# Softmax denominators of three batches per half: from a DVE reciprocal out of PSUM to an ACT copy and a POOL pow

## The diff under test

The reciprocals of the first three batches of a half are no longer taken by DVE. ACT copies the denominators from PSUM into the tile that held the reciprocals, after the copy of the product, and POOL raises them to the power -1, with a column of -1.0 broadcast as the exponent, then waits for itself and multiplies as before. The matmuls that write the denominators' bank again now wait for ACT's copy. The last batch of a half keeps its DVE reciprocals.

```diff
@@ scalar (ACT)
                     nc.scalar.activation(pv[:, :], bank[0][:, :], ACT.Copy).then_inc(s_pv, 1)
+                    if b > 1:
+                        act.wait_ge(s_alo, i * ON + b - 1)
+                    nc.scalar.activation(nrm[:, b % 2, :], bank[1 + b % 2][:, :], ACT.Copy).then_inc(s_den, 1)
@@ gpsimd (POOL)
+            nc.gpsimd.memset(minus[:, :], -1.0).then_inc(s_minus, 1)
+            pool.wait_ge(s_minus, 1)
@@
                 def normalise(b):
                     pool.wait_ge(s_pv, i * (NB - 1) + b + 1)
-                    pool.wait_ge(s_rec, i * 16 + 4 * b + 4)
+                    pool.wait_ge(s_den, i * (NB - 1) + b + 1)
+                    nc.gpsimd.tensor_tensor(nrm[:, b % 2, :], nrm[:, b % 2, :], minus[:, 0:1].broadcast_to([P, T]),
+                                            ALU.pow).then_inc(s_rcp, 1)
+                    pool.wait_ge(s_rcp, i * (NB - 1) + b + 1)
                     nc.gpsimd.tensor_tensor(nrm[:, b % 2, :], pv[:, :], nrm[:, b % 2, :], ALU.mult).then_inc(s_on, 1)
@@ vector (DVE)
                     if j == 0:
                         dve.wait_ge(s_pused, i * 8 + 2 * b + 2)
-                        if b >= 2:
-
-                            dve.wait_ge(s_alo, i * ON + b - 1)
+                        dve.wait_ge(s_alo, i * ON + b - 1)
@@
-                todo = [(b, j) for b in range(NB - 1) for j in range(GROUPS)]
                 for n in range(FIRST, len(ORDER)):
                     read(n)
-                    if n in RECIPROCALS_AT:
-                        reciprocal(*todo.pop(0))
-                for b, j in todo:
-                    reciprocal(b, j)
                 b = NB - 1
                 for j in range(GROUPS):
                     reciprocal(b, j)
-                    dve.wait_ge(s_rec, i * 16 + 4 * b + j + 1)
+                    dve.wait_ge(s_rec, i * 4 + j + 1)
@@ tensor (PE), values(b, c)
                     if c == 0 and b > 1:
-                        pe.wait_ge(s_rec, i * 16 + 4 * b - 4)
+                        pe.wait_ge(s_den, i * (NB - 1) + b - 1)
```

More of the change, by code:

```diff
@@ L51 @@
 SPLIT_AT = 2
-RECIPROCALS_AT = (28, 29, 30, 31)
 WARM = (3, 2, 2, 6, 8, 10)
@@ L82, in adaln_attn_ffn @@
         maskf = sb("maskf", [P, 2, S], F32)
+        minus = sb("minus", [P, 1], F32)
         ones2 = sb("ones2", [P, 2, 32], F32)
@@ L246, in adaln_attn_ffn @@
         s_rec = sem("s_rec")
+        s_den = sem("s_den")
+        s_minus = sem("s_minus")
+        s_rcp = sem("s_rcp")
         s_vtr = sem("s_vtr")
```

## The computation

```python
scores = jnp.einsum('bhqd,bhkd->bhqk', q, k) / math.sqrt(HEAD_DIM)
final = jnp.where(allowed, scores, NEG)
attn = jax.nn.softmax(final, axis=-1)
out = jnp.einsum('bhqk,bhkd->bhqd', attn, v)
return out @ wo.T
```

## Baseline

| | before |
|---|---|
| median of 2 runs | 433.12 us (428.81 to 437.43) |
| profiled execution, its time | 431.14 us |
| profiled execution, its span | 429.4 us |
| PE busy | 383.6 us (89%) |
| DVE busy | 241.6 us (56%) |
| ACT busy | 189.5 us (44%) |
| POOL busy | 154.8 us (36%) |
| share of the chain that ended last: PE / DVE / DMA / POOL / ACT | 78% / 6% / 5% / 4% / 2% |

### Profiler output for the unedited kernel

How to read it: one execution, slowest core, us unless ns; L and a number is a source line. 1 busy time by engine, 2 the same in 40 slices (tenths; PEclk the granted TensorE clock), 3 DMA queues, 4 the chain that set the end, 5 groups by cost and what they waited for, 6 DMA issues and landing times.

```text
span 429.4 us, 5066 instructions
## 1 busy us (share of the span) xinstructions
PE 383.6 (89%) x1809; PEld 264.7 (62%) x1809; DVE 241.6 (56%) x363; ACT 189.5 (44%) x305; POOL 154.8 (36%) x152
## 2 busy tenths in 40 slices
PE   0698978987898999999999998888899999999894
PEld 0597633322377788887889864232247878888682
DVE  0327764454663658999150677356443256999515
ACT  1745832424463336675034383234433036667210
POOL 2303773436765002325033173245568100333400
PEclk9999995888999999999999999688899999999999
DMA  7930543000221543437056154000052024343002
GB/s 245 390 132 2 215 167 128 1 3 2 98 77 57 221 153 116 147 106 253 11 147 245 40 210 157 14 3 2 1 198 98 2 98 120 126 146 102 23 0 98
DMA packets 20698, 46.72 MB, mean 109 GB/s; under 512 B 2626, under 2 KB 8642, under 8 KB 19266
## 3 DMA queue, kind: packets, MB, share of 16 engines
q1 hardware_dynamic: 19666, 46.06, 30.9%
q10 hardware_dynamic: 1008, 0.35, 0.3%
HBM read 36.31 MB, written 2.10 MB: 89 GB/s over the span
## 4 chain that ended last, share of the span: by engine, by line
PE 78%; DVE 6%; DMA 5%; POOL 4%; ACT 2%; issue 2%; SPq 1%; ACTq 1%; DVEq 0%
PE bank L1092 9%; PE bank L1091 9%; PE bank L911 7%; PE bank L889 5%; PE bank L958 5%; PE bank L981 5%; PE bank L890 5%; PE bank L891 5%; PE bank L996 4%; PE bank L1121 4%; PE bank L1122 4%; DMA arena<-shift 4%; PE bank L999 4%; PE bank L896 3%; PE bank L1096 2%
## 5 line engine op out<-in xcount | busy, mean ns | idle before, releaser
L1091 PE MATMUL bank<-arena,wf 128*128 128x512 f32 x176 | 68.5, 389 | 0.0
L1092 PE MATMUL bank<-arena,wf 128*128 128x512 f32 x176 | 68.5, 389 | 0.0
L733 DVE TENSOR_REDUCE mx<-bank 128x4 f32<-128x512 f32 x64 | 42.2, 685 | 41.8 <-PE bank L958 41.8
L501 ACT ACTIVATE slots<-bank 128x512 f32<-128x512 f32 x64 | 37.2, 596 | 58.6 <-PE bank L999 36.3
L637 POOL TENSOR_SCALAR_AFFINE_SELECT slots<-slots 128x512 f32<-128x512 f32 x64 | 39.7, 633 | 57.3 <-ACT slots L501 57.0
L981 PE MATMUL bank<-arena,k 64*128 64x512 f32 x64 | 34.3, 550 | 15.4 <-DMA arena<-shift 12.1
L530 ACT ACTIVATE wf<-stage 128x512 fp32r<-128x512 int32 x32 | 20.1, 634 | 57.7 <-PE bank L1096 40.0
L753 DVE RECIPROCAL nrm<-bank 128x128 f32<-128x128 f32 x32 | 28.6, 923 | 20.5 <-PE bank L999 20.5
L981 PEld LDWEIGHTS bank<-arena,k 64*128 64x128 f32 x64 | 12.6, 201 | 43.8 <-issue 21.0
L657 POOL TENSOR_TENSOR xc<-slots,xc 128x512 fp32r<-128x512 f32 x8 | 11.0, 1375 | 77.1 <-ACT xc L547 77.1
L1091 PEld LDWEIGHTS bank<-arena,wf 128*128 128x128 f32 x176 | 33.0, 188 | 6.9
(11 more groups left out here) (143 smaller groups left out, 809.5 us busy)
## 6 DMA issues: line engine op xcount, KB each, us to landing
stage<-in_gu_q_dram SPq DMA_DIRECT2D x22, 512.0 KB, 3.9
stage<-in_dn_q_dram SPq DMA_DIRECT2D x10, 512.0 KB, 3.4
stage<-in_cond_w_dram SPq DMA_DIRECT2D x4, 1024.0 KB, 7.8
raw<-in_cond_w_dram SPq DMA_DIRECT2D x4, 1024.0 KB, 8.7
arena<-slots SPq DMA_DIRECT2D x16, 256.0 KB, 2.4
xres<-in_xT_dram SPq DMA_DIRECT2D x8, 256.0 KB, 4.1
stage<-in_c_w_dram SPq DMA_DIRECT2D x2, 1024.0 KB, 5.2
out_dram<-slots SPq DMA_DIRECT2D x8, 256.0 KB, 5.1
```

The lines of the kernel that those rows point to most:

```text
L501: nc.scalar.activation(slots[:, n, :], bank[ST_BANK[n % 2]][:, :], ACT.Exp, scale=QK_SCALE).then_inc(s_exp, 1)
L733: nc.vector.tensor_reduce(mx[:, b % 2, 4 * t:4 * t + 4, j], bank[at][:, :].rearrange("p (g k) -> p g k", g=4), AX_X, ALU.max).then_inc(s_m ...
L1091: mm(ps[w][:, :], wt[:, w, k, :], xb[:, 0, k, :], start=(k == 0), stop=False)
L1092: mm(ps[w][:, :], wt[:, w, k, :], xb[:, 1, k, :], start=False, stop=(k == KB - 1))
```

## Timing with the edit

Change in run time: +116.5%.

| | before | after |
|---|---|---|
| median | 433.12 us (428.81 to 437.43) | 929.77 us (928.92 to 930.62) |
| profiled execution, its span | 429.4 us | 927.2 us |
| PE busy | 383.6 us | 401.1 us |
| DVE busy | 241.6 us | 222.6 us |
| ACT busy | 189.5 us | 191.0 us |

The kernel takes 2.165 times as long, 95% interval 2.156 to 2.173.

What follows compares the result with a forecast made beforehand. It took a loop in which PE, ACT and POOL hand tiles to each other as the bound, not DVE. Pow delays of 8.1 us per half, 16 us for two, gave 433 + 16 = 449 us, range 434 to 486.

Steps and rivals of the forecast that it cites:

- Removing 12 DVE reciprocals per half: On DVE, idle 4.15 us ahead of the last batch's first reciprocal: removing 12 of about 0.93 us counts 0.
- the sum: Path delays of three pows of length X per half: 3X - 1.5 = 8.1 us, for two halves 16 us.
- The length of the pow: On POOL, over 128x512 ahead of the multiply: X, estimated at 3.2 us, two and a half times the multiply's 1.28.
- the worst case named: A pow of ten microseconds on POOL: 57 us added, about 490 us; the range stops a little below.
- the floor that the prediction took from the multiply's 1.28 us: On POOL, a pow can hardly be under the multiply's 1.28 us; at the multiply's cost the kernel takes 438 us.
- The forecast's direction: Whole kernel slower by over 2%, chance 0.68; within 2% 0.29, faster by over 2% 0.03.
- less 1.0, 0 and 0.5 us: Pow delays per half: X - 1.0 in batch 2, X in batch 3, X - 0.5 before the last batch's low parts.
- The copy on ACT: On ACT, the added copy takes 0.6 us, in a stretch with room for it.

## Review

### Why the prediction was wrong

The main cause of the measured outcome is the length of one instruction. On POOL a pow over 128x512 takes 81.92 us, six of them take 491.5 us, and the span grew by 497.8 us. Replaced by a multiply with the same operands and waits it takes 1.04 us, and the kernel 440.3 us.

- **Removing 12 DVE reciprocals per half was taken to buy nothing: this held, to about a microsecond.** DVE's busy time fell from 241.6 to 222.6 us and no gain can be seen. With ACT's copy kept, the kernel with the reciprocals back on DVE took 438.4 us, and the one with a multiply of 1.04 us on POOL in their place 440.3 us; the sum has 3.2 us for that multiply, so a gain of some 1.3 us is not excluded.
- **The length of the pow was taken as two and a half times the multiply, 3.2 us, with ten microseconds as the worst case named: this is the step that failed.** It measured 81.92 us, some 26 times the estimate and 8 times the worst case. The multiply's row says what it takes to bring two operands and a result through POOL, and nothing about the operation itself, which here is nearly all: 159.4 ns for each column of the tile (from 128 and 512 columns) against 2.0 ns for the multiply by the same column of exponents (1042 ns over 512 columns). Why a pow needs so long, no run shows. Even the floor that the prediction took from the multiply's 1.28 us was not one, since the multiply in the pow's own form took 1.04. The range was built on the estimate and ended at 486 us, so no outcome of this size was in it. The forecast's direction was right and is worth little beside that.
- **Each pow was taken to delay the path by its whole length, less 1.0, 0 and 0.5 us: this held.** In the first half the transpose of the maxima came 80.8 us later than before, the next multiply 163.6 and the first matmul of the output projection 245.3 us, where the sum with the measured 81.92 us has 80.9, 162.8 and 244.3. For both halves it has 2 x (3 x 81.92 - 1.5) = 488.5 us; the span grew by 497.8. Between a pow on 128 columns and on 512 the span grew by 369.0 us for 367.2 us of pow.
- **The copy on ACT was taken as free: a small miss.** With the copy and its waits but DVE's reciprocals the kernel took 438.4 us against 432.3 for the kernel before, ratio 1.015 (1.006 to 1.023). In the first half the copy is in the chain of waits once, for 0.58 us. From the first matmul behind the maxima of batch 3 to the output projection the kernel lost 4.0 us, and PE was busy for 3.7 us more there with the same 82 matmuls, at a mean granted clock of 0.68 against 0.90. Whether the copy is what lowers the clock stays open.
- **PE's clock had no term in the sum: a small miss too.** PE's busy time rose from 383.6 to 401.1 us with the same 1809 matmuls. During the first pow it does next to nothing, and then starts at the lower of its two levels, 1.2 GHz. From the windows of the trace after:

```profile
core 0: us, PE busy (x) PEld busy (x) DVE busy (x) ACT busy (x) POOL busy (x), PEclk, DMA share, GB/s
...
93.00:175.00 82.00, 3.01 (x19) 0.79 (x18) 1.56 (x3) 0.00 (x0) 81.93 (x2) 0.55 0.00 0
175.00:186.00 11.00, 7.83 (x23) 2.41 (x23) 0.28 (x1) 4.91 (x10) 6.71 (x9) 0.50 0.01 2
```

  The granted clock is 0.50 in the 11 us behind the pow. The Trainium skill, TensorE: Matmul & The Clock Gate, Part 1, has an idle array at 1.2 GHz as its default state; the trace agrees.

  Of the 9.3 us that the sum lacks, 2.6 are there when the output projections begin (1.0 in the first half; 245.9 us against 244.3 in the second, which begins at 507.31 us against 258.76 before and reaches its projection at 812.64 against 318.18). The others come behind that, 3.2 and 3.3 us, where the projection starts at the lower clock: in the second half its second matmul has 0.43 us of the chain against 0.23 before. How much of the 9.3 us is the clock and how much the copy, the runs don't part.

### What to carry to other kernels

The row of another operation on the same shape tells little of what an instruction costs: here 1.04 and 1.26 us for two multiplies, and 81.92 us for a pow. When a change brings an operation that no row of the profile shows, its length is the first thing to measure, by itself, and a range that leans on the price of another operation has to be much wider on the upper side. Work is worth moving off an engine only if that engine ends a wait: in the kernel before DVE stood idle for 4.15 us after the last of the first half's reciprocals that were taken off it. And in a loop in which each engine works in order and waits for the others, a delay on one reaches them all: here a pow on POOL kept ACT idle for 83.5 us, PE for 81.5 and DVE for 81.9.

### What the runs showed of the hardware

- Pow on POOL between two fp32 operands took 81.92 us for 128x512, 81.91 us for 8x512 and 20.72 us for 128x128: 159.4 ns for each column plus 0.32 us, by these two numbers of columns, and the same for 8 partitions as for 128. The exponent was -1.0 in all of them, a broadcast column; others were not tried.
- The multiply with a broadcast column took 1.04 us, and the one with two full operands 1.26 to 1.28 us (medians), for the same 128x512. The Trainium skill, GPSIMD Engine Reference, section 3.1, gives as the reason for a two-input floor that both reads share one port. Whether a broadcast operand takes less of that port, and so makes its form the shorter one, no run here shows.
- DVE's reciprocal over 128x128 took a median of 0.91 us from SBUF and 0.95 us from PSUM, in one kernel. The twelve pieces of a half that the change took away are about 11 us of DVE time, against 246 us of POOL time for three pows.
